# Leaving out fourteen unread matrix products ahead of the x3 transposes

### What is the reference?

```python
# layer 0: attention with a mask
A = exp(tanh((x@q) @ (x@k).T / sqrt(D) / 8) * 8) * adj
x = layernorm(x + (A / A.sum(-1)) @ x @ v)
# layer 1: edge gates
x_h = elu(x @ Wi + bi)
e = sigmoid(a_tgt[:, :, None] + a_src[:, None, :] + be) * mask
recv = elu(concat(e @ x_h, x_h * e.sum(-1)) @ Wn + bn)
x = layernorm(x + concat(recv, x_h) @ Wm + bm)
# layer 2: Chebyshev graph convolution
mul_L = stack([eye, L, 2 * (L @ L) - eye])       # L from adj and its degrees
x = layernorm(x + relu(sum_k(mul_L[k] @ x @ weight[k]) + bias))
# layer 3: five steps of a gated unit
for _ in range(5):
    m = adj @ h                                  # m_in and m_out are the same here
    u3 = h @ u3_w.T + u3_b
    z = sigmoid(concat(m, m) @ w3_w.T + w3_b + u3)
    r = sigmoid(concat(m, m) @ w4_w.T + w4_b + u3)
    hv = tanh(concat(m, m) @ w5_w.T + w5_b + (r * h @ u5_w.T + u5_b))
    h = (1 - z) * h + z * hv
x = layernorm(x + h)
```

### What does the change do?

The table that lists the unread products becomes empty, so that `keep_warm` issues nothing. All else, the order lists and the waits too, stays.

```diff
-WARM = {"x3": [(0, 0, 0, 14)]}
+WARM = {}
```

### Where does the old version spend its time?

One profiled execution on the slowest core, in us unless ns is written; L12 is line 12 of the kernel. 1 busy time (PEld: TensorE's weight loads), 2 busy tenths in 40 slices (PEclk: granted clock), 3 DMA queues, 4 the chain that ended last, 5 costly groups with the idle time before them and its releaser, 6 DMA issues.

```text
span 1965.2 us, 26575 instructions
## 1 busy us (share of the span) xinstructions
PE 1839.3 (94%) x9419; PEld 1435.2 (73%) x9419; DVE 1370.4 (70%) x3054; ACT 1344.1 (68%) x2689; POOL 922.9 (47%) x1009
## 2 busy tenths in 40 slices
PE   2999999899998999889998999989999899999997
PEld 2767777777867778587785877858777677776775
DVE  6776668766687667876678666876667766677666
ACT  0756678576775768667685667856668566685666
POOL 2364445444364443744446444463443544545445
PEclk6999999999999999999999999999999999999998
DMA  2000001000010000100000000100001000000000
GB/s 71 23 1 1 1 1 44 1 1 1 6 38 1 1 1 12 33 1 1 1 17 28 1 1 0 44 1 1 1 1 44 1 1 1 1 23 1 1 1 23
DMA packets 13479, 20.94 MB, mean 11 GB/s; under 512 B 2720, under 2 KB 5024, under 8 KB 13216
## 3 DMA queue, kind: packets, MB, share of 16 engines
q1 hardware_dynamic: 10768, 18.68, 2.8%
q10 hardware_dynamic: 2576, 0.53, 0.1%
HBM read 10.82 MB, written 8.39 MB: 10 GB/s over the span
## 4 chain that ended last, share of the span: by engine, by line
PE 76%; DVE 12%; ACT 6%; POOL 3%; issue 2%; DMA 0%; DVEq 0%; SPq 0%; ACTq 0%; POOLq 0%
PE psA L1016 7%; PE psA L1017 7%; PE psA L1048 7%; PE psB L845 5%; PE psA L840 5%; PE psB L847 5%; PE psB L846 5%; DVE E L711 4%; PE psA L846 4%; PE psA L847 4%; PE psA L845 4%; PE psA L916 3%; PE psB L916 3%; PE psB L1042 2%; PE psB L1040 2%
## 5 line engine op out<-in xcount | busy, mean ns | idle before, releaser
L388 POOL TENSOR_TENSOR S<-S,H 128x512 f32<-128x512 f32 x160 | 210.4, 1315 | 365.0 <-ACT S L531 365.0
L383 POOL TENSOR_TENSOR xT_lo<-H,xT_hi 128x512 fp32r<-128x512 f32 x160 | 215.8, 1361 | 156.8 <-ACT xT_hi L539 109.8
L1016 PE MATMUL psA<-adjT_hi,nh_hi 128*128 128x512 f32 x640 | 266.1, 416 | 7.4 <-DVE nh_lo L637 6.7
L429 ACT ACTIVATE X<-X,shift,rstd 128x128 f32<-128x128 f32 x512 | 212.0, 508 | 65.1 <-POOL shift L359 64.7
L1017 PE MATMUL psA<-adjT_hi,nh_lo 128*128 128x512 f32 x640 | 252.7, 395 | 0.0
L794 DVE SCALAR_TENSOR_TENSOR E<-E,H 128x512 f32<-128x512 f32 x160 | 139.0, 873 | 128.5 <-ACT E L525 128.5
L354 POOL TENSOR_TENSOR neg_mean<-zero_cols,mv 128x4 f32<-128x4 f32 x128 | 43.0, 336 | 314.2 <-DVE mv L654 314.2
L529 ACT ACTIVATE E<-psB,z_bias 128x512 f32<-128x512 f32 x160 | 110.5, 691 | 81.5 <-PE psB L1042 81.5
L637 DVE TENSOR_TENSOR gT_lo<-psA,gT_hi 128x512 fp32r<-128x512 f32 x160 | 107.2, 682 | 78.1 <-ACT gT_hi L521 78.1
L1048 PE MATMUL psA<-E,u5T 128*128 128x512 f32 x320 | 161.0, 593 | 0.0
L1016 PEld LDWEIGHTS psA<-adjT_hi,nh_hi 128*128 128x128 f32 x640 | 120.3, 188 | 46.5 <-DVE nh_lo L637 17.1
(11 more groups left out here) (228 smaller groups left out, 5306.6 us busy)
## 6 DMA issues: line engine op xcount, KB each, us to landing
xin<-in_x SPq DMA_DIRECT2D x32, 256.0 KB, 3.0
out<-X SPq DMA_DIRECT2D x32, 256.0 KB, 2.0
E<-in_adj SPq DMA_DIRECT2D x1, 1024.0 KB, 6.1
E<-in_L_gnn_w_w SPq DMA_DIRECT2D x3, 128.0 KB, 6.4
E<-in_L_gnn_weight SPq DMA_DIRECT2D x1, 192.0 KB, 7.2
E<-in_L_gnn_u_w SPq DMA_DIRECT2D x2, 64.0 KB, 7.7
Wm_sb<-in_L_gnn_Wm ACTq DMA_DIRECT2D x1, 128.0 KB, 7.5
E<-in_L_gnn_q SPq DMA_DIRECT2D x1, 64.0 KB, 5.8
```

Source lines behind the costliest of these rows:

```text
L383: nc.gpsimd.tensor_tensor(xT_lo[s][:, :], H[s][:, :], xT_hi[s][:, :].bitcast(F32), ALU.subtract).then_inc(pool_done[s], 1)
L388: nc.gpsimd.tensor_tensor(kept[s], kept[s], H[s][:, :], ALU.mult).then_inc(pool_done[s], 1)
L429: last = nc.scalar.activation(X[s][:, t, :], X[s][:, t, :], ACT.Identity, scale=rstd[s][:, t:t + 1], bias=shift[s][:, t:t + 1])
L1016: nc.tensor.matmul(psA[s][:, :], hi, adjT_hi[:, m, :], start=(m == 0), stop=False)
```

### How long did it take before?

| | |
|---|---|
| Time, median of 3 | 1966.28 us (1962.49 to 1971.65) |
| Profiled execution: time, span | 1967.26 us, 1965.2 us |
| TensorE (PE) busy | 1839.3 us, 94% |
| TensorE weight loads (PEld) | 1435.2 us, 73% |
| VectorE (DVE), ScalarE (ACT), GpSimd (POOL) busy | 1370.4, 1344.1, 922.9 us |
| Mean granted TensorE clock | 0.982 of full speed |
| Share of PE in the chain that ended last | 76% |
| The unread products (L879) | 112 matmuls of 128x512, first at 157.7 us, last at 1829.6 us |

### What happened to the run time?

Slower: a run takes 0.73% more time than it did.

The kernel without the unread products takes 1982.45 us (median, 1977.37 to 1983.85), against 1966.28 us. The medians are 16.2 us apart. The ratio of the means is 1.0073, with an interval of 1.0056 to 1.009, which is 14.4 us more (11.0 to 17.7). The profiled execution took 1983.85 us, its span is 1981.8 us, 16.6 us more than before.

The account below looks back on a forecast made before the run. The prediction took TensorE, busy 94% of the span, to have few gaps in which to win back lost clock: 1.2 us a round, +9.6 us in eight rounds, giving 1976 us, range 1968 to 1984.

Parts of the forecast that it names:

- a wait of TensorE for X (the hole): Ahead of the x3 transposes: the fourteen unread products exactly fill it, so removal frees about 0.05 us a round, 0.4 us in eight.
- short idle times cost the clock: Around the x3 transposes: idle for 3.2 us and 0.80 us brings a half-clock dip of some 3.4 us in nearly every round.
- such a dip is lost time: At x3: matmuls start 0.32 us apart instead of 0.18, so a work-filled dip costs 1.5 us; 1.2 us a round taken.
- two places that were left open for it: Dip starts inside the hole, costing 0.4 us, or with first product m0, costing all less about 0.3 us of idle.
- little is won back: Behind the dip: TensorE, busy 94% of the span, has few gaps, so the 1.2 us a round is not won back.
- The sum: Over the eight rounds: one dip of some 3.4 us in nearly every round, taken as 1.2 us a round, +9.6 us.
- named only as a risk: Elsewhere in the trace: a moved start of the existing x2 dip could add or take some microseconds.
- a clear loss: Whole kernel: slower by over 0.5%, chance 0.50; within 0.5%, 0.47; faster by over 0.5%, 0.03.

### Why was the prediction right, and which term was too small?

The main cause: without the unread products TensorE's granted clock falls from 1.00 to 0.50 around the x3 transposes in all eight rounds, and the products that follow start 0.43 us apart instead of 0.23. The distance from the x3 transposes of slot 0 (x3.0) to those of slot 1 (x3.1) grew from 3.42 to between 4.5 and 5.0 us in seven rounds and from 3.77 to 5.39 us in one. That is 11.0 us of the 16.6 us by which the profiled execution is longer; the means of all executions are 14.4 us apart. With 28 transposes of a constant tile in place of the fourteen products the clock stayed at 1.00 there, and the kernel took 1968.45 us against 1965.75 us beside it.

- The prediction had the products fill a wait of TensorE for X (the hole), so that their removal frees nothing. That was right. X came at 1124.10 us and its transposes at 1124.15 us, the same 0.05 us behind it as with the products in place.
- That short idle times cost the clock was right: it was read from a dip (a fall to half clock) of the kernel before that followed a gap of 1.94 us at the transposes of layer 2 (x2). The new gaps of 3.20 us and mostly 0.79 us, with 0.66 us of transposes between them, brought a dip in eight rounds of eight. With seven products left (1.58 and 0.80 us idle) it was four of eight.
- That such a dip is lost time was right. Of the two places that were left open for it, inside the hole or behind it, it was the one behind in seven rounds, where it falls mostly on the products. In one and the same execution with seven products, rounds with the hole and without the dip had 3.42 to 3.44 us from x3.0 to x3.1, as before; rounds with it 4.73 to 5.11 us. The idle time by itself cost nothing there.
- That little is won back was right: with seven products more than the fourteen the transposes started 1.47 us late at full clock, and 1.3 us of it reached the next slot. The way there wasn't seen: ScalarE copies the transposes of slot 0 before it normalises slot 1, so what delays TensorE at x3.0 also delays X of slot 1.
- The sum was too small. It took one dip of 3.4 us a round at 1.2 us, 9.6 us in all. Measured were 1.38 us a round up to the transposes of slot 1, 11.0 us in all, and in two of the eight rounds the dip lasted 6.8 us (clock 0.69 in 11 us instead of 0.84). The profiled execution had two more dips elsewhere, which were named only as a risk, and a start that was 1.9 us longer, which has nothing to do with the change. The 1976 us forecast were 6.5 us under the measured 1982.45 us, which lies in the upper part of the range up to 1984 us. The forecast left open whether there would be a clear loss at all, with chances of 0.50 for slower by over 0.5% and 0.47 for within 0.5%; the ratio of the means came out at 1.0073 (1.0056 to 1.009).

In the kernel before the grant was 0.50 from 16.3 to 50.4 us, where TensorE was busy for 10.9 of 34.1 us, and 1.00 from there to 132 us, where it was busy for 72.9 of 81.6 us. The Trainium skill, in "TensorE: Matmul & The Clock Gate", section "Part 1: The HAM clock gate", says that half rate is the default and activity releases it; the trace agrees. It also says there that the monitor runs on its own time and does not start with the kernel. That fits the seven products left in the hole, where nearly the same idle time (1.57 to 1.73 us) brought a dip in four rounds of eight, but no run here shows that it is the reason.

The eight dips at x3 last 34 us together, six of 3.4 and two of 6.8 us. They cost 11.0 us up to the transposes of slot 1, and about 5 us of dip lie behind that point. The Trainium skill, in "TensorE: Matmul & The Clock Gate", section "Terms", puts the penalty at about the time at reduced rate times (1 - K/N), where K/N is the granted share of the clock. An estimate by that rule is 34 x 0.5 = 17 us. Even if the 5 us behind cost half of their length, the measured total stays near 13 us, so the rule is an upper bound here: part of a dip fell into time in which TensorE waited.

### What carries over to other kernels?

Before unread work is deleted, look at the granted clock and at the start-to-start times of the matmuls behind it, not at the busy time: such work in a hole cost next to nothing here as long as it ended when the awaited operand came, while the empty hole cost 1.38 us a round in the products behind it. It must end there, too: seven products too many cost nearly as much as fourteen too few (1979.42 and 1982.45 us). Filling one hole need not lower the total: with the 1.94 us ahead of the x2 transposes filled as well, dips came in layer 1 and the time stayed (1966.01 against 1965.75 us). Count the dips of the whole trace before and after.

### What was not expected of the hardware?

- The length of the gap doesn't decide alone: with seven unread products left, about 1.6 us idle ahead of the x3 transposes and 0.80 us behind them (1.15 us in one round) gave a dip in four rounds and none in the other four of the same execution. In the kernel before, the gap of 1.94 us at x2 came with a dip in seven rounds and without one in the second.
- A dip can last twice as long, 6.8 us instead of 3.4. Without the unread products this came in the round in which the clock had already fallen at the x3 transposes (four of them took 1.11 us instead of 0.66), and in one in which the wait behind the transposes was 1.15 us instead of 0.79. Neither is shown to be the reason: with seven products left, the same round had the same wait of 1.15 us and a dip of 3.4 us.
- The mean clock of an execution can mislead. It is 0.981 after and 0.982 before, though there are more dips after: the profile before shows 0.50 from 16.3 to 50.4 us, the profile after 1.00. Yet in both the same products of 128x128 start 0.21 us apart there (45.05 and 45.26 us before, 45.01 and 45.22 us after), against 0.11 us later on, so the slow start is missing from the clock records after. The other executions after have 0.970 to 0.973. Stretches of the loop are the better measure.
